# Attention in a fused graph-attention and mixture-of-experts kernel: order and banks of projections in the first step, order of output chunks in the last

**Trace summary.** One profiled execution on the slowest core, in us unless ns is written; L12 is line 12 of the kernel. 1 busy time (PEld: TensorE's weight loads), 2 busy tenths in 40 slices (PEclk: granted clock), 3 DMA queues, 4 the chain that ended last, 5 costly groups with the idle time before them and its releaser, 6 DMA issues.

```text
span 810.5 us, 12870 instructions
## 1 busy us (share of the span) xinstructions
PE 779.1 (96%) x3993; PEld 672.4 (83%) x3994; DVE 579.6 (72%) x923; ACT 444.6 (55%) x685; POOL 173.4 (21%) x217
## 2 busy tenths in 40 slices
PE   3999999989999998699999999999999999999998
PEld 3997999979999887499988888888888888888886
DVE  6866744657887855886353955999999984798368
ACT  4432433356666733443244845888888784687440
POOL 4564554301100000007010100111122110011032
PEclk9999999999999999799999999999999999999999
DMA  6543334414442132337763885999999997799147
GB/s 244 188 133 126 105 130 130 159 53 156 166 147 78 53 125 99 116 105 276 296 230 109 312 360 191 359 412 410 408 406 402 405 407 275 235 389 364 74 137 278
DMA packets 52119, 183.34 MB, mean 226 GB/s; under 512 B 8093, under 2 KB 8365, under 8 KB 51909
## 3 DMA queue, kind: packets, MB, share of 16 engines
q1 hardware_dynamic: 41364, 146.52, 49.2%
q0 software_dynamic: 10720, 36.38, 12.1%
HBM read 168.60 MB, written 20.03 MB: 233 GB/s over the span
## 4 chain that ended last, share of the span: by engine, by line
PE 92%; DVE 4%; ACT 1%; DMA 1%; issue 1%; SPq 0%; DVEq 0%; ACTq 0%
PE bank L1154 29%; PE bank L1155 28%; PE bank L1156 28%; PE bank L1384 2%; PE bank L1246 2%; PE bank L1257 2%; PE bank L1424 1%; PE bank L1161 1%; DVE ring_tail L754 1%; DMA res<-x 1%; DVE ring L754 1%; ACT ring_tail L514 1%; DVE stats L774 0%; DVE res L952 0%; DVE rows L780 0%
## 5 line engine op out<-in xcount | busy, mean ns | idle before, releaser
L754 DVE TENSOR_TENSOR ring<-raw_more,ring 128x1024 fp32r<-128x1024 f32 x132 | 152.8, 1219 | 8.2 <-ACT ring L694 8.2
L1154 PE MATMUL bank<-ring,xgT 128*128 128x512 f32 x320 | 131.3, 410 | 0.0
L694 ACT ACTIVATE ring<-raw_more 128x1024 fp32r<-128x1024 f32 x124 | 124.7, 1060 | 5.5 <-PE bank L1156 5.1
L1155 PE MATMUL bank<-ring,xgT 128*128 128x512 f32 x320 | 126.5, 395 | 0.0
L1156 PE MATMUL bank<-ring,xgT 128*128 128x512 f32 x320 | 126.4, 395 | 0.0
L1154 PE MATMUL bank<-ring,ring_tail 128*128 128x384 f32 x352 | 120.9, 343 | 2.0 <-DVE qk L791 1.3
L1156 PE MATMUL bank<-ring,ring_tail 128*128 128x384 f32 x352 | 117.8, 335 | 0.0
L1155 PE MATMUL bank<-ring,ring_tail 128*128 128x384 f32 x352 | 117.8, 335 | 0.0
L754 DVE TENSOR_TENSOR ring<-raw,ring 128x1024 fp32r<-128x1024 f32 x84 | 99.3, 1221 | 9.8 <-ACT ring L694 6.2
L754 DVE TENSOR_TENSOR ring_tail<-raw,ring_tail 128x1024 fp32r<-128x1024 f32 x56 | 73.2, 1314 | 19.0 <-ACT ring_tail L514 19.0
L514 ACT ACTIVATE ring_tail<-raw 128x1024 fp32r<-128x1024 f32 x56 | 58.5, 1054 | 29.1 <-PE bank L1156 27.0
(11 more groups left out here) (211 smaller groups left out, 1413.1 us busy)
## 6 DMA issues: line engine op xcount, KB each, us to landing
raw<-weights SPq DMA_DIRECT2D x140, 512.0 KB, 4.4
raw_more<-weights SPq DMA_DIRECT2D x132, 512.0 KB, 5.8
y_dram<-y_sb POOLq DMA_DIRECT2D x20, 512.0 KB, 6.9
y_dram<-x POOLq DMA_DIRECT2D x11, 512.0 KB, 3.6
res<-x SPq DMA_DIRECT2D x3, 512.0 KB, 4.0
xn_dram<-rows POOLq DMA_DIRECT2D x3, 512.0 KB, 2.9
out<-res SPq DMA_DIRECT2D x6, 256.0 KB, 4.7
mask_dram<-edge_w,edge_at POOLq DMA_INDIRECT x48
```

The lines of the kernel that those rows point to most:

```text
L694: a.activation(hi(dst + k), raw_of(r), ACT.Copy).then_inc(hi_done, 1)
L754: return v.tensor_tensor(dst, src, f32(high), ALU.subtract)
L1154: mm(ps, l_hi, r_hi, start=start, stop=False)
L1155: mm(ps, l_hi, r_lo, start=False, stop=False)
```

**Timings so far.**

| | us |
|---|---|
| median of three runs | 812.48 (812.11 to 813.11) |
| the profiled execution | 812.08 |
| its span on the core | 810.5 |
| PE busy | 779.1 |
| DVE busy | 579.6 |
| ACT busy | 444.6 |
| POOL busy | 173.4 |

**Task.**

```python
q = x @ wq.T + bq
k = x @ wk.T + bk
v = x @ wv.T + bv
q2 = (q @ wiq.T + biq).reshape(N, H, D).transpose(1, 0, 2)
k2 = (k @ wik.T + bik).reshape(N, H, D).transpose(1, 0, 2)
v2 = (v @ wiv.T + biv).reshape(N, H, D).transpose(1, 0, 2)
scores = jnp.einsum('hnd,hmd->hnm', q2, k2) * scale + mask[None]
attn = jax.nn.softmax(scores, axis=-1)
out = jnp.einsum('hnm,hmd->hnd', attn, v2)
out = out.transpose(1, 0, 2).reshape(N, OUT_F)
return out @ wo.T + bo
```

**Change tried.** It has four edits.

1. In step 0 `between(0, 0)` (the first half of projection 2) stands ahead of the scores and not behind those of tiles 0 and 1. In the other steps nothing moves.
2. Projection 3 goes to bank 7; before, it went to bank 6 like projection 2.
3. The waits that go with this: projections 2 and 3 wait for the eviction of projection m - 2 and no longer for that of m - 1.
4. In step 7 the chunks 0 and 1 of `wo_part(1, 0)` wait for three masked scores of that step (its bank is free then); the wait for the fourth stands behind them, ahead of `wo_part(2, 0)`. Before, the wait for the fourth stood ahead of both.

```diff
         def pair_bank(m):
-            return bank[7 if m == 1 else 6]
+            return bank[7 if m in (1, 3) else 6]
...
                 if p < PAIRS - 1:
                     m = 2 * p + 2 + part // 2
                     if part % 2 == 0:
-                        pe.wait_ge(proj_lo, PAIR0 + m)
+                        pe.wait_ge(proj_lo, PAIR0 + (m if m > 3 else m - 1))
                         pe.wait_ge(lo_done, P_IQK + m + 1)
                     pair_part(m, range(4 * (part % 2), 4 * (part % 2) + 4))
...
                 elif (p, part) == (PAIRS - 1, 1):
+                    pe.wait_ge(sm_done, 3 * HEADS - 3)
+                    wo_part(1, 0, range(0, 2))
                     pe.wait_ge(sm_done, 3 * HEADS - 2)
-                    wo_part(1, 0, range(0, 2))
                     wo_part(2, 0, range(0, 2))
...
                     turn_prob(was, 1)
+                if not p:
+                    between(p, 0)
                 if new:
                     pe.wait_ge(proj_lo, PAIR0 + 2 * p + 2)
                     if p:
                         pe.wait_ge(sm_done, 6 * p)
                     scores(p, 0)
                     scores(p, 1)
-                between(p, 0)
+                if p:
+                    between(p, 0)
                 if ready:
                     turn_prob(was, 2)
```

**Estimate beforehand.** PE, busy for 96% of the span, was taken to bound the kernel. Step 0's 1.5 us and the last step's 1.45 made 2.95 us off the 812.48 median: 809.5 us, range 808.4 to 811.1.

**Outcome.** New time over old: 0.9967, so close to no change.

The changed kernel takes 809.38 us (median of six runs, 807.60 to 809.95) against 811.90 (six runs, 810.90 to 813.11). The ratio is 0.9967, with a 95% interval of 0.9957 to 0.9977: 2.7 us faster by the ratio, 1.9 to 3.5 by the interval. That the two times lie 0.1 us apart is in part luck: the forecast started from 812.48, the median of three runs, and with six runs the kernel before stands at 811.90, while the gain is a little smaller than 2.95. The profiled execution took 809.54 us with a span of 808.0, 2.5 less than the span of before.

What follows compares the result with a forecast made beforehand.

Steps and rivals of the forecast that it cites:

- The sum: Whole kernel: 1.5 us from step 0 plus 1.45 from the last step, 2.95 us faster.
- Step 0, half of projection 2 ahead: Step 0: the 1.32 us wait ahead of scores(0, 0) goes and pair 2 ends 1.0 us earlier.
- The new wait ahead of scores(0, 2): Step 0: PE waits 0.65 us for the second masked score, no longer hidden by the half projection.
- Step 0, second bank: Pair 3 in bank 7: its 1.32 us wait goes; the wait ahead of scores(1, 0) grows to about 1.7.
- DVE's queue of 5.3 us: Step 0: DVE works without a gap from pair 2's eviction, delaying pair 3's eviction and scores(1, 0).
- The two sums: Step 0 gain up to scores(1, 0): 1.3 us by idle time, 1.5 us by starts; 1.5 was taken.
- The last step: Step 7: six matmuls of wo_part(1, 0) run before the fourth masked score; all twelve end 1.45 us earlier.
- The cover at wo_ready(3): Last step: piece P_O + 3 is split before PE needs it, with 0.4 us to spare.
- Less in step 0: Rival: DVE's queue binds more or a margin fails; step 0 gives 0 to 0.5 us, 810.5 to 811.0; chance 0.11.
- more: Rival: DVE is ready earlier in step 0; up to 4.8 us gained, 807.7; chance 0.04.
- The transfers give the pace: Rival: weight transfers set the rate behind the attention, 520 to 580 us; no change, 812.5; chance 0.05.
- Slower, by the clock: Rival: the new wait at step 1's start lowers PE's clock, costing 5.1 us; 814.7; chance 0.03.

Runs made afterwards that it cites:

- the order alone: Kernel before, with only half of projection 2 moved ahead of the scores in step 0; projection 3 in bank 6, last step as before: 810.68 us, ratio 0.9988.
- the bank alone: Kernel before, with only projection 3 in bank 7 and its wait changed; order and last step as before: 811.66 us, ratio 0.9995.
- norm_split_behind: Changed kernel, all projection 2 ahead of scores(0, 2), DVE's second split behind pair 3's eviction, piece P_GU + 1's split behind the second norm: 807.42 us.
- the first step alone: Kernel before, with only the step 0 edits (order, second bank, their waits); last step as before: 810.12 us, ratio 0.9974.
- the last step alone: Kernel before, with only the edit of the last step, wo_part(1, 0) ahead of the wait for the fourth masked score: 810.44 us, ratio 0.9981.

**Why the prediction was right, and where it was off.**

**The sum** was 2.95 us; the two profiles show 1.52 + 1.38 = 2.90 where it arises, and the ratio 2.7. The events behind the attention were to come 2.9 to 3.0 us earlier and come 2.75 to 2.86 earlier.

**Step 0, half of projection 2 ahead.** Shown by the order alone: 0.92 us against 1.0 of the working. The new wait ahead of scores(0, 2) was sized at 0.65 and is 0.60.

**Step 0, second bank.** The step that decided was to ask what is late next. By PE's waits alone the bank was worth 1.32 us, and with the last wait 1.99; DVE's queue of 5.3 us, counted row by row, left 0.5, and the run with the bank alone gives 0.60. The wait of 1.70 us ahead of scores(1, 0) is where it went, and shortening the queue by one split brought 1.00 of it back. The two sums that I had left side by side for step 0, 1.3 by idle time and 1.5 by starts, are told apart: starts were right, since a restart of the stream behind a wait costs about 0.3 us that the list of waits doesn't count.

**The last step.** 1.45 forecast, 1.38 and 1.40 measured. The term that was mis-sized is the start of the other six: I let them end 1.45 us behind 280.67, and they take 1.51 (279.20 to 280.71), as they start anew behind a short wait. The cover at wo_ready(3) held: DVE ended the split of piece P_O + 3 at 280.02 + 2.36 = 282.38, and PE came to it at 282.84, 0.46 us later (0.4 was forecast).

**The tail** wasn't in the sum. The last matmul is 2.79 us earlier and the span 2.5; 0.3 us lies in the sums and stores behind it, which no step of the forecast had looked at.

**The rivals.** *Less in step 0* and *more* fell by the rows above, though DVE's fixed order, named against *more*, was most of the obstacle: with one split moved, 1.0 us more is there. *The transfers give the pace*: between 520 and 580 us the changed kernel moves nearly as much, and PE issues 278 instructions in 60 us with no idle time; the 2.8 us are still there at the last matmul.

```profile
520.00:580.00 60.00, 60.00 (x278) 48.46 (x277) 55.12 (x59) 50.20 (x66) 10.07 (x12) 1.00 1.02 406
```

The Trainium skill (Perfetto Trace Analysis, Engine Utilization) gives about 435 GB/s as what one core's 16 DMA engines reach together; the 412 and 406 GB/s here are below it and agree with it. By the 358 GB/s that the same section counts as 100% for a core the stretch passes for memory bound, from which the prediction had read that the gain would be nil. The measurement differs, and it decides: the gain went through the stretch whole. *Slower, by the clock*: it didn't come in step 1, where PE waited 1.70 us and the next matmuls kept their distance. But my reason against it was too strong. I had argued from one wait of 1.56 us without a fall, and in one profile of norm_split_behind the clock fell behind a wait of 1.57. There it cost 1.5 us, not the 5.1 that I had priced.

**What to carry to other kernels.**

A wait that goes is worth its length only until the next queue is late. Before you count it, add up what stands in the other engine's list between the event that starts it and the instruction that releases yours; here 1.32 us were worth 0.60, and moving one split behind an eviction was worth more than the second bank. Where such a piece of work is moved behind, follow who waits for its end too: here a later split meant a later transfer, and this held up another engine's queue. Gains at two places far apart in one stream of PE added up here (1.52 + 1.40); measure each from an event close by, as whole times scatter by more than the effect.

**What the runs showed of the hardware that I had not expected.**

**The clock behind the second norm.** The router's 24 matmuls run at the lower level at first, and how many of them do so differs between executions of the same work. From the first of them to the first of the shared expert it took 342.80 - 336.67 = 6.13 us before, 6.24 after, 5.42 with the first step alone and 6.88 with the last step alone: 1.5 us of scatter from this place, by when the clock comes back.

**The start.** The first wait of PE, for the normalised rows of x, is 11.6 us in some profiles and 12.6 in the changed kernel's. DVE's eviction of pair 1 stands at 163.73 in one and at 165.36 in another with the same code ahead of it. Together these two places (1.6 and 1.5 us) are as large as the effect of the whole change, and can account for single times of one kernel lying 2 to 3 us apart; that they are all of it isn't shown.

**A fall of the clock inside a stream.** After 1.57 us of waiting PE ran at full rate for 1.8 us more (341.99 to 343.80), and only then at 1.2 GHz, for about 3.2 us. What decides it is open: behind waits of 1.56 and 1.70 us in other places it stayed up.
